# One v load per attention tile, its keys split into even and odd columns, with biased scores in a ring of their own

## The chip, the cores and the metric

The kernel runs on one core of one Trainium2 chip. The metric is the device time of one execution in microseconds; below it is the median of several runs. One more execution was taken by the hardware profiler; all rows come from that one.

## The reference

One layer of a vision model on x of shape 2 x 256 x 56 x 56. Each pixel is a token of 256 channels, 6272 tokens in all.

```
x = x + conv(layernorm_over_channels(x))         # neighbourhood attention, 8 heads of 32, window 7 x 7
t = tokens(x);  t = t + ffn(layernorm(t))        # 8 experts of 256-1024-256, the best 2 per token

q, k, v = xh @ w_qkv.T + b_qkv                   # q times 32 ** -0.5
attn[pixel, i, j] = q[pixel] . k[row0 + i, col0 + j] + rpb[head, ...]     # window's start clipped at the border
a = softmax(attn over the 49 keys)
out = sum(a * v over the 49 keys) @ w_proj.T + b_proj
```

The order in which a pixel's keys are listed is free, as long as scores, probabilities and v rows use the same one.

## The kernel before

Three stages follow each other on the core. Stage A (`stage_a`) normalises x, computes q, k and v and stores them to scratch memory: q and k as `qk_hi` and `qk_lo` (a float16 and its remainder), v as `v_rows`, one row of 520 float16 values (1040 bytes) per token with value and remainder. Its outputs pass through the tiles `h_o_hi`, `h_o_lo` and `h_v_sb`. Stage B (`stage_b`, lines 620 to 992) is the attention. Stage C (`routed_experts`) projects, adds, picks experts and runs them.

Stage B works in tiles of 8 x 8 pixels. A tile's 64 queries see a patch of 14 x 14 = 196 keys (`KR`, `KCOL`, `KEYS`); masks and bias rows take out what lies beyond a pixel's own window. An image has 7 bands of 7 tiles. The 14 tiles of one band in both images form a `pair`; a pair's first half is image 0 (s = 0), its second image 1. Heads are taken two together on the 128 lanes (64 queries of head a, 64 of head b), two such head pairs (u = 0, 1) a step, and two steps a tile (`SPT`). So there are 28 steps in a pair and 196 in the stage. The order of the work is written out by hand; step k of each engine does, with fixed lags:

- TensorE: scores of step k into `ps_s` (line 777); behind waits, transposes of the probabilities of step k - 6 (line 791) and the values product of step k - 8 (line 809). At a tile's first values step it waits for `o_free` (a free output bank, from VectorE) and then for `v_in[t]` (lines 799 to 802).
- VectorE: bias, scale and running minimum of the negated score in one operation for each u (line 852), from `ps_s` to the ring `s_sb` of 7 slots (`RING`) and to `neg_max`; in every other step the casts of two steps' probabilities to float16 (line 871, lag 2); for a tile the reciprocal of the sums and the normalised output (lines 878 and 886, lag 10), and the release of `v_free` and `o_free` (lag 11).
- ScalarE: two exponentials, in place in `s_sb` (line 930), and the copy of the transposed probabilities out of PSUM (line 961, lag 5). It also issues the stores of the outputs (line 691) and two of each half's key loads (line 121).
- GpSimd: the remainder of the float16 probabilities (line 984), two steps at a time.
- SyncE: only issues DMAs, in program order (lines 712 to 730). For each tile it waits for `v_free` and issues the loads of v for the same column seven tiles on (`load_values`, lines 137 to 141). After the second tile of a half it also waits for `qk_used` and issues `load_half`, the keys and queries of that half for the next band: four key loads and six query loads (lines 117 to 128), in the outer bands a mask too.

A tile's v lies in `h_v` as [98 partitions, 7 columns of tiles, 2, 520]: the 196 keys of the patch are cut into its upper and its lower seven rows (`KC_ROWS` = 7), each 98 keys, one on each partition, and each half is one DMA. The transposes take the probabilities in the same two halves of 98 (`n * CK`), and the values product multiplies half m with `v_st[:, t, m]`. Probabilities are in the order (row, column).

Of the kernel before, what the change touches and what calls it, by code (L numbers as in the profile page):

```python
# [6 lines left out]
F32 = mybir.dt.float32  # L7
# [5 lines left out]
ACT = mybir.ActivationFunctionType  # L13
# [13 lines left out]
KR, KCOL = QR + WIN - 1, QC + WIN - 1  # L27
KEYS = KR * KCOL
# [3 lines left out]
GROUPS = TOKENS // BAND  # L32
TPG = BAND // QT
TILES = TOKENS // QT
KC_ROWS = KR // 2
CK = KC_ROWS * KCOL
MODC = 24
NEG = -30000.0
BIAS_R, BIAS_C = KR + HALF * 2, KCOL + HALF * 2
# [35 lines left out]
def key_col(t):  # L75
    return min(max(QC * t - HALF, 0), W - KCOL)
# [59 lines left out]

def load_values(queue, ht, v_rows, s, t, r0):
    grid = v_rows.rearrange("(b h w) c -> b h w c", b=B, h=H)
    for j in range(2):
        queue.dma_start(ht["v"][:, t, j, :], grid[s, bass.ds(r0 + j * KC_ROWS, KC_ROWS), key_col(t):key_col(t) + KCOL, :]  # L140
                        ).then_inc(ht["v_in"][t], 16)


def stage_a(nc, x, wqkv, bqk, brow, rpb, w1, ident, rpb_pad, rpb_cols, qk_hi, qk_lo, v_rows, bias, w1s, ht, q_mask, k_mask,
# [480 lines left out]
def stage_b(nc, qk_hi, qk_lo, v_rows, bias, q_mask, k_mask, ident16, attn, x, wproj, wg, bg, ident, consts, tri,  # L625
# [6 lines left out]
    with ExitStack() as c:  # L632
# [4 lines left out]
            return c.enter_context(nc.semaphore(name))  # L637

        K2 = 2 * KEYS
        RING = 7  # L640
        LANES = 2 * TQ
        PVW = 2 * HD + 2

# [1 line left out]
        s_sb = sb("b_s", [LANES, RING, K2], F32)  # L645
# [3 lines left out]
        neg_max = sb("b_neg_max", [LANES, RING, 2], F32)  # L649
# [6 lines left out]
        ident_in, q_mask_in, band_in, v_in = (ht[n] for n in ("ident_in", "q_mask_in", "band_in", "v_in"))  # L656
# [3 lines left out]
        p_ok = sem("b_p_ok")  # L660
# [19 lines left out]
        STEPS = TP * SPT  # L680
        CAST_LAG, T_LAG, EVAC_LAG, V_LAG = 2, 6, 5, 8
        NORM_LAG, FREE_LAG, STORE_LAG = 10, 11, 12

        def earlier(k, lag, first):

# [12 lines left out]
        with nc.Block() as block:  # L698
# [60 lines left out]
            @block.tensor  # L759
            def _(pe):  # L760
                pe.wait_ge(ident_in, 16)
                pe.wait_ge(clear, 1)
                pe.wait_ge(q_mask_in, 32)
                pe.sem_inc(o_free, 2)

                def scores(j, opens):

                    s, t = j // SPS, j // SPT % COLS
                    if j == 0 and opens:
                        pe.wait_ge(ht["first_in"], 13 * 16)  # L770
                    elif j % SPS == 0:
                        pe.wait_ge(band_in[s], 13 * 16)
                        pe.sem_inc(band_in[s], -13 * 16)  # L773
                    for u in range(2):
                        hp = 2 * (j % SPT) + u
                        for rows, q, k in ((128, q_st1, k_st1), (96, q_st2, k_st2)):
                            mm = pe.matmul(ps_s[:, j % 4, u * KEYS:(u + 1) * KEYS],  # L777
                                           q[0:rows, s, hp].rearrange("p h (q t) -> p t (h q)", t=COLS)[:, t, :],
                                           k[0:rows, s, hp, :].rearrange("p (r w) -> p r w", w=W
                                                                         )[:, :, key_col(t):key_col(t) + KCOL],  # L780
                                           start=q is q_st1, stop=q is q_st2)
                    mm.then_inc(s_ok, 1)
                    return j % SPS == SPS - 1

                def transposes(j):

                    for u in range(2):
                        for half in range(2):
                            for n in range(2):
                                m = 4 * u + 2 * half + n  # L790
                                last = pe.transpose(ps_p[:, j % 2, m * LANES:(m + 1) * LANES],  # L791
                                                    p16[:, j % RING, half * K2 + u * KEYS + n * CK:][:, 0:128], id_b[:, :])
                    last.then_inc(t_ok, 1)

                def values(j, signals=()):
                    n = j // SPT
                    t = n % COLS
                    if j % SPT == 0:
                        pe.wait_ge(o_free, 1)
                        pe.sem_inc(o_free, -1)  # L800
                        pe.wait_ge(v_in[t], 32)
                        pe.sem_inc(v_in[t], -32)  # L802
                    for u in range(2):
                        hp = 2 * (j % SPT) + u
                        terms = [(m, half, part) for m in range(2) for half, part in ((0, 0), (0, 1), (1, 0))]
                        for i, (m, half, part) in enumerate(terms):
                            width = 2 * HD if part else PVW
                            at = hp * VW + part * PVW
                            last = pe.matmul(ps_o[:, n % 2, hp * PVW:hp * PVW + width], pt_sb[:, j % 4, 4 * u + 2 * half + m, :],  # L809
                                             v_st[:, t, m, at:at + width], start=i == 0, stop=i == len(terms) - 1)  # L810
                            if u == 0 and i < len(signals):
                                last.then_inc(signals[i], 1)
                    if j % SPT == SPT - 1:
                        last.then_inc(o_ok, 1)

                def pair(first, last):
                    used = {q: 0 for q in (lo_ok, pt_ok)}

                    def take(q):
                        used[q] += 1  # L820
                        pe.wait_ge(q, used[q])

                    for k in range(STEPS + (V_LAG if last else 0)):
                        tr, va = (earlier(k, lag, first) for lag in (T_LAG, V_LAG))
                        if tr is not None and tr < STEPS:
                            take(lo_ok)
                        if first and 4 <= k < T_LAG:
                            pe.wait_ge(m_ok, 2 * (k - 4) + 2)
                        band_done = scores(k, first) if k < STEPS else False
                        if va is not None:  # L830
                            take(pt_ok)
                        if tr is not None and tr < STEPS:
                            transposes(tr)
                        if va is not None:
                            values(va, (qk_used, qk_used2) if band_done else ())
                    for q, n in used.items():
                        pe.sem_inc(q, -n)

                pair(True, False)
                with pe.Fori(1, BANDS - 1):  # L840
                    pair(False, False)
                pair(False, True)

            @block.vector
            def _(dve):
                dve.wait_ge(clear, 1)

                def bias_and_max(j, u, off):
                    t, hp = j // SPT % COLS, 2 * (j % SPT) + u
                    y, xx = off + WIN - 1, key_col(t) - t * QC + WIN - 1  # L850
                    dve.wait_ge(s_ok, j + 1)
                    dve.tensor_tensor_reduce(  # L852
                        out=s_sb[:, j % RING, u * KEYS:(u + 1) * KEYS].rearrange("p (r w) -> p r w", w=KCOL),
                        in0=ps_s[:, j % 4, u * KEYS:(u + 1) * KEYS].rearrange("p (r w) -> p r w", w=KCOL),
                        in1=bias[:, hp, y:y + KR, xx:xx + KCOL], scale=-1.0, scalar=3.0e38, op0=ALU.add, op1=ALU.min,
                        accum_out=neg_max[:, j % RING, u:u + 1]).then_inc(m_ok, 1)

# [3 lines left out]
                def pair(off, first, last):  # L861
# [34 lines left out]
                        dve.sem_inc(o_free, 1)  # L896

                    for k in range(STEPS + (FREE_LAG + 1 if last else 0)):
                        if k < STEPS:
                            bias_and_max(k, 0, off)  # L900
                        n = tile_of(earlier(k, FREE_LAG, first))
                        if n is not None:
                            release(last and k >= FREE_LAG and n >= TP - SP_TILES)
                        if k < STEPS:
                            bias_and_max(k, 1, off)
                        n, ca = tile_of(earlier(k, NORM_LAG, first)), earlier(k, CAST_LAG, first)
                        if n is not None:
                            invert(n)
                        if ca is not None and ca < STEPS and ca % 2:
                            cast(ca - 1)  # L910
                            cast(ca)
                        if n is not None:
                            normalise(n)
# [10 lines left out]
            def _(act):  # L924
                act.activation(warm[:, :], op["eps"][:, :], ACT.Exp)

                def exponential(j, u):
                    act.wait_ge(m_ok, 2 * j + u + 1)
                    p = s_sb[:, j % RING, u * KEYS:(u + 1) * KEYS]
                    act.activation(p, p, ACT.Exp, bias=neg_max[:, j % RING, u:u + 1], scale=-1.0).then_inc(p_ok, 1)  # L930

                def store(r, n, h):
                    if h == 0:
# [1140 lines left out]
```

## Time and profile before

| | us |
|---|---|
| median of 3 runs | 1150.71 |
| lowest and highest | 1150.48, 1154.35 |
| span of the profiled execution | 1203.5 |
| stage B in it, first to last bias operation | 161.5 to 431.6 |
| busy in the whole span: TensorE, VectorE, ScalarE, GpSimd | 1081.0, 734.4, 748.2, 722.9 |

The page names no time of the profiled execution beside its span, so the span stands for it; it lies 52.8 us over the median. Three stages follow each other, so shares of the whole span say little about one of them. How the rows are read: a timeline row gives start, duration, engine and line, operation, tiles written and read, and in brackets the idle time before it and what ended that. PE is TensorE's matmul, DVE is VectorE, ACT is ScalarE, POOL is GpSimd, SPq is the queue of SyncE. The prefix `b_` marks stage B's tiles, `h_` those that stages A and B share.

### The profile page before, as it was taken

How to read it: one execution, taken by the hardware profiler on the slowest of the kernel's cores; microseconds unless marked ns; L12 is line 12 of the kernel's file. 1: busy time of each engine (PE TensorE's matmuls, PEld its weight loads, DVE VectorE, ACT ScalarE, POOL GpSimd, SP SyncE). 2: the span in 40 equal slices, each digit the busy share in tenths (PEclk: the TensorE clock that was granted, in tenths of full speed). 3: DMA queues.
4: the chain of work that ended last, by engine and by line, in shares of the span. 5: the costliest groups of instructions: out<-in, count | busy, mean ns of one | idle time of the engine just before them, and what ended most of it. 6: DMA issues, size and time to landing. Idle time of an engine off the chain costs nothing. (4 is left out here: it accounts for less than half of the span.)

```text
span 1203.5 us, 36681 instructions
## 1 busy us (share of the span) xinstructions
PE 1081.0 (90%) x11665; PEld 947.0 (79%) x11665; DVE 734.4 (61%) x2676; ACT 748.2 (62%) x1776; POOL 722.9 (60%) x782
## 2 busy tenths in 40 slices
PE   4898879998999979777669999999999999999995
PEld 2666669898989968666557888888888888888985
DVE  7887878899889856555646754444444444444341
ACT  3666578898889855334357655555555555555862
POOL 6323356676666633655656766666666666666574
PEclk9999989999989989777769999999999999999998
DMA  6889898787878747666746745433343444353423
GB/s 178 245 245 268 235 250 206 197 204 193 201 183 207 193 108 240 222 196 210 211 153 179 164 66 74 57 52 55 52 56 56 56 50 52 52 122 56 113 33 36
DMA packets 199420, 172.22 MB, mean 143 GB/s; under 512 B 74990, under 2 KB 189470, under 8 KB 198886
## 3 DMA queue, kind: packets, MB, share of 16 engines
q1 hardware_dynamic: 158198, 127.79, 40.0%
q0 software_dynamic: 21984, 31.18, 14.9%
q10 hardware_dynamic: 19104, 11.52, 4.5%
q8 instruction: 77, 1.26, 0.4%
q14 instruction: 57, 0.47, 0.1%
HBM read 94.61 MB, written 63.58 MB: 131 GB/s over the span
## 5 line engine op out<-in xcount | busy, mean ns | idle before, releaser
L1551 ACT ACTIVATE c_xn<-ce_ps,keep_b 128x256 f16<-128x256 f32 x392 | 201.7, 515 | 216.6 <-PE ce_ps L1393 216.3
L1407 PE MATMUL ce_ps<-w2s,c_xn 128*128 x1696 | 282.1, 272 | 0.0
L1882 DVE TENSOR_TENSOR c_x<-c_xt,c_xn 128x256 f16<-128x256 f32 x424 | 183.1, 435 | 161.0 <-ACT c_xt L1551 137.2
L984 POOL TENSOR_TENSOR b_p<-b_s,b_p 128x392 f16<-128x392 f32 x196 | 178.9, 933 | 97.4 <-DVE b_p L871 85.0
L1407 PE MATMUL ce_ps<-w2s,c_x 128*128 x848 | 231.1, 273 | 0.0
L1393 PE MATMUL ce_ps<-o_a_attn,w1s 128*128 128x256 f16 x1968 | 222.2, 273 | 1.9 <-DVE c_x L1882 1.9
L1393 PEld LDWEIGHTS ce_ps<-o_a_attn,w1s 128*128 x1968 | 185.3, 98 | 32.1 <-issue 2.7
L1551 ACT ACTIVATE c_xt<-ce_ps,keep_b 128x256 f32<-128x256 f32 x392 | 204.1, 521 | 0.0
L1407 PEld LDWEIGHTS ce_ps<-w2s,c_xn 128*128 128x128 f16 x1696 | 164.1, 98 | 22.0 <-issue 0.2
L1595 POOL DMA_INDIRECT out<-c_xs,o_a_attn x90 | 146.8, 1632 | 49.2 <-issue 19.9
L930 ACT ACTIVATE b_s<-b_s,b_neg_max 128x196 f32<-128x196 f32 x392 | 159.0, 459 | 0.3 <-DVE b_neg_max L852 0.2
L1571 POOL DMA_INDIRECT slots<-c_xs,c_slot x98 | 100.9, 1030 | 96.3 <-DVE c_slot L1715 70.4
L852 DVE CUSTOM_DVE_ANT_1 b_s<-b_ps_s,bias 128x196 f32<-128x196 f32 x392 | 130.8, 358 | 25.3 <-PE b_ps_s L777 22.2
L961 ACT COPY b_pt<-b_ps_p 98x512 int32<-98x512 int32 x196 | 114.5, 584 | 34.8 <-PE b_ps_p L791 26.4
L791 PE MATMUL b_ps_p<-h_ident,b_p 128*128 128x128 f16 x1568 | 123.7, 223 | 1.2 <-POOL b_p L984 1.0
L777 PE MATMUL b_ps_s<-h_k,h_q 128*128 128x196 f16 (+1 forms) x784 | 116.8, 274 | 7.3 <-PEq L773 3.1
L1603 POOL TENSOR_SCALAR c_xs<-c_xs,e_gate 128x256 f32<-128x256 f32 x102 | 100.6, 1000 | 37.5 <-DVE c_xs L1899 35.4
L809 PE MATMUL b_ps_o<-h_v,b_pt 98*128 98x66 f16 (+1 forms) x2352 | 107.0, 195 | 16.1 <-PEq L802 16.0
L791 PEld LDWEIGHTS b_ps_p<-h_ident,b_p 128*128 128x128 f16 x1568 | 106.9, 100 | 2.5 <-POOL b_p L984 1.2
L809 PEld LDWEIGHTS b_ps_o<-h_v,b_pt 98*128 98x128 f16 x2352 | 93.2, 99 | 17.9 <-issue 17.9
L1899 DVE SCALAR_TENSOR_TENSOR c_xs<-ce_ps,o_x 128x512 f32<-128x512 f32 x49 | 33.9, 691 | 109.2 <-PE ce_ps L1407 100.2
L1407 PEld LDWEIGHTS ce_ps<-w2s,c_x 128*128 128x128 f16 x848 | 82.9, 98 | 9.1
(195 smaller groups left out, 1771.3 us busy)
## 6 DMA issues: line engine op xcount, KB each, us to landing
h_v<-v_rows SPq DMA_DIRECT2D x196, 99.5 KB
a_w_in<-in_w SPq DMA_DIRECT2D x16, 512.0 KB, 4.6
c_w_in<-in_w SPq DMA_DIRECT2D x16, 512.0 KB
v_rows<-h_v_sb SPq DMA_DIRECT2D x14, 455.0 KB, 7.7
a_x<-in_x SPq DMA_DIRECT2D x14, 448.0 KB, 6.1
qk_hi<-h_o_hi SPq DMA_DIRECT2D x14, 448.0 KB, 5.2
qk_lo<-h_o_lo SPq DMA_DIRECT2D x14, 448.0 KB, 7.4
attn<-o_a_attn ACTq DMA_DIRECT2D x192, 32.0 KB, 5.1
```

Source lines behind the costliest of these rows:

```text
L777: mm = pe.matmul(ps_s[:, j % 4, u * KEYS:(u + 1) * KEYS], q[0:rows, s, hp].rearrange("p h (q t) -> p t (h q)", t=COLS)[:, t, :], k[0:rows, ...
L791: last = pe.transpose(ps_p[:, j % 2, m * LANES:(m + 1) * LANES], p16[:, j % RING, half * K2 + u * KEYS + n * CK:][:, 0:128], id_b[:, :])
L809: last = pe.matmul(ps_o[:, n % 2, hp * PVW:hp * PVW + width], pt_sb[:, j % 4, 4 * u + 2 * half + m, :], v_st[:, t, m, at:at + width], star ...
L852: dve.tensor_tensor_reduce(out=s_sb[:, j % RING, u * KEYS:(u + 1) * KEYS].rearrange("p (r w) -> p r w", w=KCOL), in0=ps_s[:, j % 4, u * KE ...
L930: act.activation(p, p, ACT.Exp, bias=neg_max[:, j % RING, u:u + 1], scale=-1.0).then_inc(p_ok, 1)
L961: act.copy(pt_sb[:, ev % 4, :, :].rearrange("p m q -> p (m q)").bitcast(I32), ps_p[0:CK, ev % 2, :].bitcast(I32)).then_inc(pt_ok, 1)
L984: pool.tensor_tensor(p16[:, m % RING, K2:2 * K2], s_sb[:, m % RING, :], p16[:, m % RING, 0:K2], ALU.subtract).then_inc(lo_ok, 1)
L1393: mm = pe.matmul(ps_h[:, hc % 4, 0:ST], w1s[:, bass.ds(e, 1), w, a:a + 128].rearrange("p a n -> p (a n)"), rows_of_tile(m, 2 * p + k), sta ...
L1407: mm = pe.matmul(ps_y[:, s, h * C:(h + 1) * C], g[:, s, hc, h * 128:(h + 1) * 128], w2s[:, bass.ds(experts[h], 1), w, a:a + C].rearrange(" ...
L1551: last = act.activation(dst, ps_h[:, hc % 4, 0:ST], ACT.Gelu, bias=b1_sb[:, bass.ds(e * HC + hc, 1)], scale=1.0 / WSCALE)
L1595: pool.indirect_dma_start(out=out, out_offset=bass.IndirectOffsetOnAxis(ap=at_token, axis=0), in_=y_f[:, n % 4, h, :], in_offset=None, com ...
L1882: dve.tensor_tensor(g_lo[:, s, hc, :], gf[:, hc % 4, :], g_hi[:, s, hc, :], ALU.subtract).then_inc(gs_ok, 1)
```

## The change

- `load_values` issues one DMA instead of two. The patch's 14 columns are seen as 7 pairs; partition (row, pair) receives the even and the odd column's v, which lie side by side in memory (2080 bytes). `h_v[:, t, 0]` now holds the 98 keys of even columns, `h_v[:, t, 1]` those of odd ones. `CK` stays 98.
- TensorE waits for 16 instead of 32 on `v_in[t]`.
- Bias and maximum write their scores, still in the order (row, column), to a new ring of four slots (`RAW`), which lies in `h_o_hi`, a tile of stage A, read as float32 (`biased`).
- The exponential reads a slot with stride two, first the 98 even columns and then the 98 odd ones, and writes to `s_sb` side by side. Casts, remainders, transposes and values product are as before.
- Before VectorE's first and third step it waits for stage A's two last stores out of `h_o_hi`.

```diff
--- before.py
+++ after.py
@@ -32,8 +32,7 @@
 GROUPS = TOKENS // BAND
 TPG = BAND // QT
 TILES = TOKENS // QT
-KC_ROWS = KR // 2
-CK = KC_ROWS * KCOL
+CK = KR * KCOL // 2
 MODC = 24
 NEG = -30000.0
 BIAS_R, BIAS_C = KR + HALF * 2, KCOL + HALF * 2
@@ -136,9 +135,9 @@
 
 def load_values(queue, ht, v_rows, s, t, r0):
     grid = v_rows.rearrange("(b h w) c -> b h w c", b=B, h=H)
-    for j in range(2):
-        queue.dma_start(ht["v"][:, t, j, :], grid[s, bass.ds(r0 + j * KC_ROWS, KC_ROWS), key_col(t):key_col(t) + KCOL, :]
-                        ).then_inc(ht["v_in"][t], 16)
+    w0 = key_col(t)
+    pairs = grid[s, bass.ds(r0, KR), w0:w0 + KCOL, :].rearrange("r (w j) c -> r w (j c)", j=2)
+    queue.dma_start(ht["v"][:, t, :, :].rearrange("p j c -> p (j c)"), pairs).then_inc(ht["v_in"][t], 16)
 
 
 def stage_a(nc, x, wqkv, bqk, brow, rpb, w1, ident, rpb_pad, rpb_cols, qk_hi, qk_lo, v_rows, bias, w1s, ht, q_mask, k_mask,
@@ -637,7 +636,7 @@
             return c.enter_context(nc.semaphore(name))
 
         K2 = 2 * KEYS
-        RING = 7
+        RING, RAW = 7, 4
         LANES = 2 * TQ
         PVW = 2 * HD + 2
 
@@ -681,6 +680,13 @@
         CAST_LAG, T_LAG, EVAC_LAG, V_LAG = 2, 6, 5, 8
         NORM_LAG, FREE_LAG, STORE_LAG = 10, 11, 12
 
+        raw = ht["o_hi"][:, :, :, :].rearrange("p s m n -> p s (m n)").bitcast(F32)
+
+        def biased(j, u):
+
+            i, at = j % RAW, (j % 2) * K2 + u * KEYS
+            return raw[:, i // 2, at:at + KEYS]
+
         def earlier(k, lag, first):
 
             return k - lag if k >= lag else (None if first else k - lag + STEPS)
@@ -798,8 +804,8 @@
                     if j % SPT == 0:
                         pe.wait_ge(o_free, 1)
                         pe.sem_inc(o_free, -1)
-                        pe.wait_ge(v_in[t], 32)
-                        pe.sem_inc(v_in[t], -32)
+                        pe.wait_ge(v_in[t], 16)
+                        pe.sem_inc(v_in[t], -16)
                     for u in range(2):
                         hp = 2 * (j % SPT) + u
                         terms = [(m, half, part) for m in range(2) for half, part in ((0, 0), (0, 1), (1, 0))]
@@ -850,7 +856,7 @@
                     y, xx = off + WIN - 1, key_col(t) - t * QC + WIN - 1
                     dve.wait_ge(s_ok, j + 1)
                     dve.tensor_tensor_reduce(
-                        out=s_sb[:, j % RING, u * KEYS:(u + 1) * KEYS].rearrange("p (r w) -> p r w", w=KCOL),
+                        out=biased(j, u).rearrange("p (r w) -> p r w", w=KCOL),
                         in0=ps_s[:, j % 4, u * KEYS:(u + 1) * KEYS].rearrange("p (r w) -> p r w", w=KCOL),
                         in1=bias[:, hp, y:y + KR, xx:xx + KCOL], scale=-1.0, scalar=3.0e38, op0=ALU.add, op1=ALU.min,
                         accum_out=neg_max[:, j % RING, u:u + 1]).then_inc(m_ok, 1)
@@ -896,6 +902,8 @@
                         dve.sem_inc(o_free, 1)
 
                     for k in range(STEPS + (FREE_LAG + 1 if last else 0)):
+                        if first and k in (0, 2):
+                            dve.wait_ge(ht["stored_hi"][k // 2], 16)
                         if k < STEPS:
                             bias_and_max(k, 0, off)
                         n = tile_of(earlier(k, FREE_LAG, first))
@@ -926,8 +934,9 @@
 
                 def exponential(j, u):
                     act.wait_ge(m_ok, 2 * j + u + 1)
-                    p = s_sb[:, j % RING, u * KEYS:(u + 1) * KEYS]
-                    act.activation(p, p, ACT.Exp, bias=neg_max[:, j % RING, u:u + 1], scale=-1.0).then_inc(p_ok, 1)
+                    p = s_sb[:, j % RING, u * KEYS:(u + 1) * KEYS].rearrange("p (m k) -> p m k", m=2)
+                    act.activation(p, biased(j, u).rearrange("p (k m) -> p m k", m=2), ACT.Exp,
+                                   bias=neg_max[:, j % RING, u:u + 1], scale=-1.0).then_inc(p_ok, 1)
 
                 def store(r, n, h):
                     if h == 0:
```

## Rows read from the trace of the kernel before

**Rows 1.** One line's instructions (ns min/median/max, first and last start): bias and maximum.
```profile
L852 DVE CUSTOM_DVE_ANT_1 b_s<-b_ps_s,bias x392: 348/361/365, 161.5 to 431.6; 128x196 f32<-128x196 f32 x196
```

**Rows 2.** Stretches, busy us by engine (instructions), clock, DMA share, GB/s.
```profile
240.00:280.00 40.00, 37.95 (x734) 37.53 (x732) 38.05 (x198) 36.41 (x90) 27.39 (x30) 1.00 0.80 197
280.00:320.00 40.00, 36.47 (x686) 36.05 (x683) 35.57 (x187) 34.79 (x86) 26.07 (x29) 0.96 0.78 193
161.50:431.60 270.10, 249.19 (x4564) 245.37 (x4562) 242.35 (x1253) 237.05 (x582) 175.03 (x192) 0.95 0.80 195
```

**Rows 3.** Timeline of VectorE: start, us, engine line op, what, count.
```profile
250.36 0.63 DVE L871 CAST b_p<-b_s 128x392 f16<-128x392 f32 x2
...
252.93 0.63 DVE L871 CAST b_p<-b_s 128x392 f16<-128x392 f32 x2
```

**Rows 4.** Timeline of TensorE in two stretches.
```profile
294.22 0.53 PE L809 MATMUL b_ps_o<-h_v,b_pt 98*128 98x66 f16 x12 [1.77 <-PEq L802]
...
303.12 0.59 PE L777 MATMUL b_ps_s<-h_k,h_q 128*128 128x196 f16 x4
...
305.61 0.59 PE L777 MATMUL b_ps_s<-h_k,h_q 128*128 128x196 f16 x4
```

**Rows 5.** Timeline of ScalarE.
```profile
302.16 0.57 ACT L961 COPY b_pt<-b_ps_p 98x512 int32<-98x512 int32 x1
...
305.69 0.59 ACT L961 COPY b_pt<-b_ps_p 98x512 int32<-98x512 int32 x1
```

**Rows 6.** Timeline of GpSimd.
```profile
251.07 1.82 POOL L984 TENSOR_TENSOR b_p<-b_s,b_p 128x392 f16<-128x392 f32 x2 [0.75 <-DVE b_p L871]
```

**Rows 7.** Waits from 172 to 440 us: in total, times, longest.
```profile
DVE b_s L852 <- PE b_ps_s L777: 20.0, 18, 2.6
...
PE b_ps_o L809 <- PEq L802: 16.0, 11, 2.6
...
PE b_ps_s L777 <- PEq L773: 3.1, 1, 3.1
```

**Rows 8.** Stretches behind the longer stalls.
```profile
218.70:222.10 3.40, 3.35 (x40) 3.33 (x41) 1.27 (x6) 1.00 (x3) 0.50 (x1) 0.51 0.49 165
...
351.80:358.70 6.90, 6.25 (x71) 6.16 (x72) 3.02 (x16) 2.58 (x6) 2.24 (x3) 0.51 0.48 159
```

**Rows 9.** Timeline of SyncE's issues.
```profile
267.20 13.54 SPq L140 DMA_DIRECT2D h_v<-v_rows  x14
280.94 0.48 SPq L117 DMA_DIRECT2D h_k<-qk_hi  x1
...
286.35 14.18 SPq L140 DMA_DIRECT2D h_v<-v_rows  x14
```

**Rows 10.** Issues of the v loads (ns min/median/max).
```profile
L140 SPq DMA_DIRECT2D h_v<-v_rows x196: 737/775/1569, 151.9 to 427.1; - x196
```

**Rows 11.** Issues of the key loads of one kind.
```profile
L117 SPq DMA_DIRECT2D h_k<-qk_hi x26: 316/430/1134, 163.9 to 397.4; - x26
```

**Rows 12.** ScalarE's stores of the outputs in stage B: us from issue to landing.
```profile
DMA to landing us min/median/max: 1.8/5.1/8.2
```

**Rows 13.** Stage A's stores of h_o_hi to landing, the last one, VectorE at step 2.
```profile
DMA to landing us min/median/max: 4.7/5.2/9.7
...
156.43 0.60 SPq L250 DMA_DIRECT2D qk_hi<-h_o_hi  x1
...
162.78 0.36 DVE L852 CUSTOM_DVE_ANT_1 b_s<-b_ps_s,bias 128x196 f32<-128x196 f32 x1
```

**Rows 14.** ScalarE's exponential, two casts with and without stride, and a long operation.
```profile
L930 ACT ACTIVATE b_s<-b_s,b_neg_max x392: 442/460/496, 161.9 to 432.0; 128x196 f32<-128x196 f32 x196
...
L443 ACT CAST h_o_hi<-a_ps_q x28: 511/532/541, 24.2 to 153.8; 128x448 f16<-128x448 f32 x28
...
L445 ACT ACTIVATE h_o_hi<-a_ps_q,a_b_qk x28: 634/645/653, 25.1 to 155.0; 128x448 f16<-128x448 f32 x28
...
L433 ACT ACTIVATE a_w_in<-a_w_in x16: 1041/1060/1112, 21.1 to 152.4; 128x1024 f32<-128x1024 f32 x16
```

## The prediction

> **What bounds the kernel now.** The change lies in the attention stage alone, so I first find that stage in the page's slices and groups and then ask, engine by engine, which one sets its pace. It runs from the first biased scores on VectorE at 161.5 us to the last at 431.6 [rows 1]: 270.1 us for 196 steps, 1.38 us a step. The stretches show three engines over 85% busy in it, with TensorE's clock full in one and below full in the next [rows 2]. No busy share decides between them, so each engine's own pace is read where nothing holds it up.
>
> VectorE: two steps (one tile) from cast to cast are 250.36 to 252.93, that is 2.57 us without an idle gap: 1.285 us a step [rows 3]. TensorE at full clock: from the scores at 303.12 to those at 305.61 two steps take 2.49 us, 1.245 us a step [rows 4]. ScalarE: from the copy at 302.16 to the third after it at 305.69 it needs 3.53 us, 1.177 us a step with two exponentials, the copy and a store's issue in it [rows 5]. GpSimd is busy 1.82 us in each 2.57 [rows 6]. So VectorE alone would need 195.5 x 1.285 = 251.2 us, and the stage takes 18.9 us more.
>
> Where they go is in the waits: TensorE idles 16.0 us in 11 places at the values step, released by line 802, behind the waits for o_free and for v (of the two it is v: o_free comes from VectorE, which in those gaps has done its work and is idle too), and 3.1 us once at line 773, the wait for a half's keys and queries. VectorE's own idle time says the same from the other side: 20.0 us in 18 places, waiting for scores [rows 7]. After the longer of these stalls the clock is at the lower of its two levels (1.2 instead of 2.4 GHz): 0.51 from 218.7 to 222.1 and from 351.8 to 358.7, the first and the longest of four after stalls at v [rows 8]. There 3.4 us hold 40 matmuls where at full clock 734 in 40 us [rows 2] make 62.
>
> Why v is late: SyncE issues back to back. From 267.20 it spends 13.54 us on 14 v loads (0.97 us each, 0.775 us of it the instruction), then 5.4 us on the keys and queries of a half (280.94 to 286.35), then again 14 v loads [rows 9, 10]. That is 19.0 us for seven tiles, and seven tiles of VectorE are 18.0 us, of TensorE 17.4. The queue is the slowest thing in the stage. It falls behind, and the v load that stands behind a half's load comes too late once in seven tiles: one such stall is 1.77 us, at 294.22 [rows 4], for a load issued in the run that begins at 286.35.
>
> **The change, part by part.**
> *Half the v loads.* 196 issues become 98, and two runs of 1040 bytes become one of 2080. The trace has no load of this form. Bounds for the instruction: 0.32 us, the shortest key load, and 1.57, twice the present one, since its source has 14 rows where each of the two had 7 [rows 10, 11]. I take 0.775, the row with the same 98 partitions, so the pitch stays 0.97. Then seven tiles cost SyncE 7 x 0.97 + 5.4 = 12.2 us against VectorE's 18.0, and it waits for v_free instead of being waited for. It stays hidden up to a pitch of (18.0 - 5.4) / 7 = 1.8 us. At the lower bound nothing more is won: hidden is hidden.
>
> *The transfer itself.* The DMA engines are 0.80 busy on average over the stage [rows 2], so their queues matter too: the bytes are the same, the packets half as many. Here a rule of the Trainium skill can be weighed (DMA: Bandwidth & Descriptors, "Why a DMA increments its semaphore by 16 and not by 1"): a transfer is spread over the largest number up to 16 that divides the slowest dimension of both sides. By it the old load (7 rows, 98 partitions) uses 7 engines and the new one (14 rows, 98 partitions) 14. With even spreading the 0.80 leaves room already; by the rule the seven would be above that mean and the new form relieves them. No row here shows the DMA engines one by one. Either way the load gets no slower, and the sum is the same; the rule only speaks against rival 3.
>
> *Does the late v load come in time?* After the half's load is issued (5.4 us), v for the third tile is issued at once. The slot is freed three steps after its values (lags 8 and 11) and used again 14 steps later, so 11 steps of 1.285 us, 14.1 us, are left. No row has the landing of a v load; the stores of this stage, on the same DMA engines, land in 5.1 us in the median and 8.2 at most [rows 12]. 5.4 + 1 + 5.1 = 11.5 us is in time; with 8.2 it is 14.6, half a microsecond late. I take the median and count the 11 stalls as gone, and with them the low clock behind them; at the upper end seven to eleven stalls of 0.5 us would stay. What is late next is VectorE, at 1.285 us a step: TensorE's 1.245 can't be reached, as VectorE also gives back the output banks (o_free, one step ahead of their use) and so holds TensorE to its own pace.
>
> *VectorE's new output.* Bias and maximum write the same 196 values to another buffer; 0.36 us each as now [rows 3]. No wait is added in the loop: before step k the casts have already waited for the exponentials of step k-4, the last reader of that slot of four. The two waits added at the start are for stores of stage A. The second, before step 2's scores, concerns the store issued at 156.43; such stores land in 4.7 us at the least, 5.2 in the median, 9.7 at the most [rows 13], so 161.1 to 166.1, and step 2's first operation starts at 162.78 [rows 13]. Bounds 0 and 3.3 us; I take 0, the median. Queued behind it are VectorE's following operations, for which ScalarE's exponentials wait.
>
> *The exponential with stride two.* It is 0.460 us now [rows 14]. Nearest rows: the cast at line 443 reads 448 PSUM values with stride eight in 0.532, the one at line 445 reads as many side by side, with a bias, in 0.645 [rows 14]; stride costs nothing there. Reading SBUF with a stride isn't in the trace. From 1060 ns for 1024 values and 460 for 196 one value costs 0.725 ns [rows 14]. Bounds: 0.44, today's shortest, and 0.60, with each value at double price. I take 0.46. ScalarE has 1.285 - 1.177 = 0.108 us a step to spare, so up to 0.054 us more per exponential is free.
> The Trainium skill (SBUF — State Buffer, "Door 1: The DMA port swizzle", the note on cachelines) says that SBUF reads need at least two hits per 16-byte line for full rate and slow down below that. Stride two in float32 has exactly two where stride one has four, so by it 0.46 stays, but on the very edge of the rule. The trace has no such read that could test it; past that edge lies the first rival.
>
> *TensorE, GpSimd, copies, casts.* The same shapes and counts; even and odd columns only change which keys meet.
>
> *The sum, in the profiled execution.* 18.9 us over VectorE's pace. At the start something stays: the 3.1 us wait at line 773 is for keys that lie behind v loads and other traffic. With two v loads fewer ahead (1.9 us) I halve it, 1.5 us, and keep 0.9 us for slow clock behind it. 18.9 - 2.4 = 16.5 us, so the span goes from 1203.5 to 1187. The timed runs' median is 1150.71, 52.8 us below the profiled span, for which the page gives no other time; I scale by 0.956 to 15.8 and, as tracing may lengthen the very transfers that stall, take 15: **1135.7 us**.
>
> **Rivals.**
> 1. *ScalarE becomes the bound (slower).* Each of 392 exponentials pays 0.142 us for the stride. ScalarE then needs 1.177 + 0.284 = 1.461 us a step, 285.6 us in all, 15.5 more than today: 1166. It is slower than before from 0.102 us more per exponential on. For it: ScalarE is nearly full (34.79 of 40 us busy with stalls, 36.41 without) [rows 2]. Against it: line 443. Chance 0.09.
> 2. *The queue stays the bound.* The new load's issue costs double (14 source rows): pitch 1.94 with two gaps, 19.0 us for seven tiles, as now: 1150. For it: v loads are already twice as dear to issue as key loads with more runs [rows 10, 11], so something in the shape is paid for. Chance 0.10.
> 3. *Part of it.* The stall behind a half's load remains, shortened, because the transfers and not the issues hold it (DMA 0.80 busy): half of 16 us, 1143. Also the case where untraced runs stall less. Chance 0.17.
> 4. *More than all of it.* TensorE's pace is reached: 195.5 x 1.245 = 243.4, 26.7 us less, 1125. Rows 3 speak against it. Chance 0.04.
> The forecast itself has the remaining 0.60.
>
> **How the numbers follow.** The forecast's own range is 1131 to 1140 (19 us gained to 11). The range for 8 in 10 reaches up over rival 3 and into rival 2, to 1151, and down to 1129; rival 1 and most of 4 lie outside. About 0.5%, 5.8 us, is what a measurement of this kernel can tell from no change. Faster by more: forecast, rival 4 and most of rival 3, 0.77. Within: rival 2 and the rest of 3, 0.13. Slower: rival 1 and what I don't see, 0.10.
>
> **What would show it.** Right: no wait at the v line in the stage beyond a microsecond or two, gaps on SyncE before its v loads, cast to cast 2.57 us throughout, first to last bias operation in 251 to 254 us, clock 1.00 in the stage, exponentials at 0.46. Rival 1 shows in exponentials over 0.51 and VectorE waiting less for TensorE than ScalarE is waited for; rival 2 in v issues of 1.5 us; rival 3 in remaining waits for v with SyncE idle. The prediction is wrong if the stage isn't shorter by 10 us or more, or if the time goes elsewhere, for instance into the stage that follows.

## The result, and the profile after

The changed kernel takes 1133.2 us (median of 4 runs, 1132.16 to 1135.75), the kernel before 1151.63 (now 4 runs, 1150.48 to 1154.35). The ratio is 0.9837, with a 95% interval of 0.9817 to 0.9856: 18.4 us less. The profiled execution of the changed kernel took 1132.93 us, its span is 1131.1.

Where the gain lies is seen in one line of the trace, bias and maximum, whose first and last start bound the attention stage (columns as in [rows 1]):

```profile
L858 DVE CUSTOM_DVE_ANT_1 h_o_hi<-b_ps_s,bias x392: 347/360/364, 163.4 to 415.3; 128x196 f32<-128x196 f32 x196
```

The stage takes 251.9 us instead of 270.1 [rows 1], 18.2 us less: all but 0.2 us of the gain. In stretches (busy us of TensorE, its weight loads, VectorE, ScalarE, GpSimd, each with its instructions, then granted clock, DMA share and GB/s):

```profile
163.40:415.30 251.90, 247.71 (x4564) 241.23 (x4562) 240.80 (x1254) 240.51 (x581) 174.94 (x192) 0.98 0.84 208
...
240.00:280.00 40.00, 39.74 (x747) 38.90 (x743) 38.59 (x203) 38.67 (x94) 28.10 (x31) 1.00 0.84 212
...
415.30:1131.10 715.80, 676.71 (x6230) 590.20 (x6229) 364.70 (x1116) 418.17 (x1050) 485.48 (x525) 0.97 0.51 112
```

Against [rows 2] the stage does the same 4564 matmuls, VectorE is busy as long as before (240.80 us to 242.35), and the granted clock is 0.98 instead of 0.95. In the middle VectorE has 203 instructions in 40 us where it had 198 and 187.

The waits, from 172 to 415 us (in total, times, longest):

```profile
DVE h_o_hi L858 <- PE b_ps_s L783: 1.7, 3, 0.9
```

VectorE waited 20.0 us for scores in 18 places [rows 7]; now 1.7 in 3. TensorE's two rows of [rows 7], 16.0 us at v and 3.1 at the keys, have no counterpart left. The stage from 172 to 420 us seen from the queue of SyncE:

```profile
SPq L140 <- DVEq L901: 77.0, 56, 2.4
```

Now the queue waits, 77.0 us in all, for `v_free` from VectorE; in the kernel before the same view had 8.0 us in 12 places. Its timeline (start, duration, issue, count):

```profile
253.29 0.34 SPq L116 DMA_DIRECT2D h_k<-qk_hi  x1
...
258.58 12.44 SPq L140 DMA_DIRECT2D h_v<-v_rows  x7
271.21 0.39 SPq L116 DMA_DIRECT2D h_k<-qk_hi  x1
...
276.87 12.49 SPq L140 DMA_DIRECT2D h_v<-v_rows  x7
```

A half's load is still 5.3 us (253.29 to 258.58). The seven v loads behind it stretch over 12.4 us because each waits for its slot, not because they need the time. The two instructions that changed their form:

```profile
L140 SPq DMA_DIRECT2D h_v<-v_rows x98: 802/816/1202, 153.7 to 410.0; - x98
...
L938 ACT ACTIVATE b_s<-h_o_hi,b_neg_max x392: 452/480/535, 163.9 to 415.7; 128x196 f32<-128x196 f32 x196
```

And VectorE's timeline, cast to cast:

```profile
283.70 0.63 DVE L877 CAST b_p<-b_s 128x392 f16<-128x392 f32 x2
...
286.27 0.63 DVE L877 CAST b_p<-b_s 128x392 f16<-128x392 f32 x2
...
288.84 0.63 DVE L877 CAST b_p<-b_s 128x392 f16<-128x392 f32 x2
```

2.57 us for two steps, exactly the pace of [rows 3], now without the stalls between.

### The profile page after: what moved, and what is told of

Its sections match the earlier page's. It is cut to its first block and busy times, and to the rows that moved or that the text cites. A ratio compares the mean times of both kernels' runs of the same rounds, so it can differ in the third digit from the quotient of the medians.

```text
span 1131.1 us, 36473 instructions
## 1 busy us (share of the span) xinstructions
PE 1055.8 (93%) x11665; PEld 923.4 (82%) x11665; DVE 732.6 (65%) x2676; ACT 751.0 (66%) x1776; POOL 725.4 (64%) x782
## 5 line engine op out<-in xcount | busy, mean ns | idle before, releaser
L1604 POOL DMA_INDIRECT out<-c_xs,o_a_attn x90 | 150.4, 1671 | 49.0 <-issue 19.9
L938 ACT ACTIVATE b_s<-h_o_hi,b_neg_max 128x196 f32<-128x196 f32 x392 | 167.3, 483 | 0.3 <-DVE b_neg_max L858 0.3
L858 DVE CUSTOM_DVE_ANT_1 h_o_hi<-b_ps_s,bias 128x196 f32<-128x196 f32 x392 | 130.7, 358 | 8.8 <-PE b_ps_s L783 4.7
L797 PE MATMUL b_ps_p<-h_ident,b_p 128*128 128x128 f16 x1568 | 120.9, 220 | 1.0 <-POOL b_p L993 1.0
L797 PEld LDWEIGHTS b_ps_p<-h_ident,b_p 128*128 128x128 f16 x1568 | 103.4, 98 | 2.8 <-POOL b_p L993 1.2
L815 PE MATMUL b_ps_o<-h_v,b_pt 98*128 98x66 f16 (+1 forms) x2352 | 103.6, 193 | 1.2 <-issue 0.9
L815 PEld LDWEIGHTS b_ps_o<-h_v,b_pt 98*128 98x128 f16 x2352 | 89.9, 97 | 2.2 <-issue 1.6
```

The lines of the kernel that those rows point to most:

```text
L858: dve.tensor_tensor_reduce(out=biased(j, u).rearrange("p (r w) -> p r w", w=KCOL), in0=ps_s[:, j % 4, u * KEYS:(u + 1) * KEYS].rearrange(" ...
L938: act.activation(p, biased(j, u).rearrange("p (k m) -> p m k", m=2), ACT.Exp, bias=neg_max[:, j % RING, u:u + 1], scale=-1.0).then_inc(p_o ...
L1604: pool.indirect_dma_start(out=out, out_offset=bass.IndirectOffsetOnAxis(ap=at_token, axis=0), in_=y_f[:, n % 4, h, :], in_offset=None, com ...
```

## The experiments

Two theories stood against each other. Theory A: the number of issues on SyncE set the stage's pace, and halving it is the gain. Theory B: the transfer did, through its wider source (14 rows a DMA instead of 7) or its longer runs. Beside them: that the ring or the stride matters, and that VectorE is what bounds the stage now. Diffs are against the changed kernel; a line of "..." stands for omitted lines.

**before_again.** The kernel before once more, for a second profile on the chip of the next three.

> The kernel before, unchanged, profiled once more. The first profile of it has a span of 1203.5 us where the timed runs take 1151; that of the changed kernel has 1131.1 where the timed runs take 1133. If the attention stage is what I read (270.1 us, 16.0 us of waits for v in 11 places), it comes out again within 2 us, and the surplus of some 50 us lies in the stage behind it, which I expect 50 us shorter here. If the stalls were an accident of that one execution, the attention stage is nearer 252.

It took 1150.91 us with a span of 1149.1; the stage lasted 271.8 us, the waits for v 16.9 us in 9 places. Both lie within 2 us of the first trace, as expected. So the stalls of the first trace belong to the kernel. What doesn't is the surplus of 52.8 us in its span. The stretch behind the stage in the first trace of the kernel before:

```profile
431.60:1203.50 771.90, 702.55 (x6230) 610.38 (x6229) 365.41 (x1116) 418.51 (x1050) 482.81 (x525) 0.93 0.48 104
```

and in this second one:

```profile
433.80:1149.10 715.30, 678.30 (x6231) 591.60 (x6229) 364.89 (x1116) 418.05 (x1050) 489.57 (x525) 0.97 0.51 112
```

The first execution took 56.6 us longer there, at a lower granted clock, and none in the attention stage. What lowered the clock in that one execution stays open.

**two_issues.** The new layout and the new exponential, but v comes in two DMAs, even and odd columns, 14 rows each.

```diff
-    pairs = grid[s, bass.ds(r0, KR), w0:w0 + KCOL, :].rearrange("r (w j) c -> r w (j c)", j=2)
-    queue.dma_start(ht["v"][:, t, :, :].rearrange("p j c -> p (j c)"), pairs).then_inc(ht["v_in"][t], 16)
+    for j in range(2):
+        half = grid[s, bass.ds(r0, KR), w0:w0 + KCOL, :].rearrange("r (w j) c -> r w j c", j=2)[:, :, j, :]
+        queue.dma_start(ht["v"][:, t, j, :], half).then_inc(ht["v_in"][t], 16)
...
-                        pe.wait_ge(v_in[t], 16)
+                        pe.wait_ge(v_in[t], 32)
```

> The changed kernel, but each tile's v in two DMAs again, one of the even and one of the odd columns: 14 source rows and 98 partitions each, runs of 1040 bytes, 196 issues as before. Queue theory (SyncE's issues set the pace): the pitch of a v issue stays near 1 us, seven tiles cost 14 x 1.0 + 5.4 = 19 us again, VectorE's first to last bias operation takes 266 to 271 us and the time is that of the kernel before, 1148 to 1152. Transfer theory (the DMA engines were too slow with seven source rows): these loads are spread like the new one, so the stage stays at 252 us and the time at 1133 to 1136.

Measured: 1154.12 us, ratio 1.0003 (0.9978 to 1.0028), stage 160.7 to 433.8, 273.1 us, each some 2 us above what the queue theory expected. The whole gain is gone. Its waits at v (in total, times, longest):

```profile
PE b_ps_o L816 <- PEq L809: 19.4, 10, 3.2
```

and SyncE's timeline, which has no gap here, with the step of TensorE that waits for the first load of the row at 269.70:

```profile
249.48 14.72 SPq L141 DMA_DIRECT2D h_v<-v_rows  x14
264.44 0.34 SPq L116 DMA_DIRECT2D h_k<-qk_hi  x1
...
269.70 14.11 SPq L141 DMA_DIRECT2D h_v<-v_rows  x14
...
274.33 0.53 PE L816 MATMUL b_ps_o<-h_v,b_pt 98*128 98x66 f16 x12 [2.19 <-PEq L809]
```

Seven tiles and the load of a half take the queue 20.2 us (249.48 to 269.70) against VectorE's 18.0. The 14 rows alone bring nothing, then; either the issues or the run length does it.

The same rows tell how fast a v load is. Where TensorE stands at the wait for v, its next matmul starts when the load has landed. From the start of the tile's first issue to that matmul it is 4.6 us here (269.70 to 274.33), and 4.6 to 6.2 in all ten such stalls. In the kernel before, with seven rows a DMA, it was 7.9 us (286.35 in [rows 9] to 294.22 in [rows 4]), and 7.3 to 10.3 in nine stalls. So the 14-row form lands sooner, and none of that reached the end: the load is late because it is issued late.

**extra_issues.** The changed kernel with one more tiny DMA beside each v load: same shape, but 16 bytes a run instead of 2080, into a tile that nothing reads. TensorE waits for both.

```diff
     queue.dma_start(ht["v"][:, t, :, :].rearrange("p j c -> p (j c)"), pairs).then_inc(ht["v_in"][t], 16)
+    queue.dma_start(ht["few"][:, t, :], pairs[:, :, 0:8]).then_inc(ht["v_in"][t], 16)
...
-                        pe.wait_ge(v_in[t], 16)
+                        pe.wait_ge(v_in[t], 32)
```

> The changed kernel with 98 more DMAs on SyncE, one behind each v load, of the same 14 rows and 98 partitions but of 16 bytes a run (1.6 KB in all); TensorE waits for both. The bytes and the spread of the v loads stay those of the change, only the issues are as many as before. Queue theory: seven tiles cost SyncE 14 x 1.0 + 5.4 = 19.4 us again, waits for v of 15 us or more, first to last bias operation 266 to 273 us, time 1148 to 1155. If it is the DMA engines' load that made v late and not the issuing: stage 252 to 255 us, 1133 to 1137.

Measured: 1151.01 us, ratio 0.9992 (0.9966 to 1.0018), stage 268.7 us. The wait at v is back:

```profile
PE b_ps_o L817 <- PEq L810: 20.0, 11, 3.4
```

The timeline of SyncE shows what the tiny load costs; the last row is the step of TensorE that waits for the load at 267.01:

```profile
267.01 0.85 SPq L141 DMA_DIRECT2D h_v<-v_rows  x1
...
271.06 0.82 SPq L141 DMA_DIRECT2D h_v<-v_rows  x1
271.98 0.82 SPq L142 DMA_DIRECT2D h_few<-v_rows  x1
273.00 0.81 SPq L141 DMA_DIRECT2D h_v<-v_rows  x1
273.92 0.81 SPq L142 DMA_DIRECT2D h_few<-v_rows  x1
274.92 0.82 SPq L141 DMA_DIRECT2D h_v<-v_rows  x1
...
273.64 0.53 PE L817 MATMUL b_ps_o<-h_v,b_pt 98*128 98x66 f16 x12 [1.43 <-PEq L810]
```

1.5 KB or 199 KB, the issue is 0.82 us and the pitch 0.97. The big loads still have their runs of 2080 bytes and their 14 rows, and the gain is gone all the same. Theory A holds in this: 196 issues are enough to lose everything, whatever they carry. Nor do the 98 tiny transfers delay the others. The stores of 32 KB that ScalarE issues in the same stretch land sooner than in the kernel before (172 to 265 us, median us to landing, first extra_issues, then the kernel before):

```profile
attn<-o_a_attn ACTq DMA_DIRECT2D x64, 32.0 KB, 3.1
...
attn<-o_a_attn ACTq DMA_DIRECT2D x63, 32.0 KB, 5.3
```

And from the start of its issue to TensorE's next matmul a stalled v load takes 6.6 us here (267.01 to 273.64), 5.7 to 7.6 in all eleven stalls, nearly always less than in the kernel before.

**seven_engines.** One DMA per tile, same bytes and runs, but the source is walked pair of columns by pair, so that its slowest dimension is 7 instead of 14. The v rows so come to other partitions than the probabilities of their keys; the amount of work is the same.

```diff
-    pairs = grid[s, bass.ds(r0, KR), w0:w0 + KCOL, :].rearrange("r (w j) c -> r w (j c)", j=2)
+    pairs = grid[s, bass.ds(r0, KR), w0:w0 + KCOL, :].rearrange("r (w j) c -> w r (j c)", j=2)
```

> The changed kernel with the same single load of 98 partitions and 2080 bytes, but its source walked pair by pair (7 pairs, then 14 rows) in place of row by row: the slowest source dimension is 7 again. The v rows so land on other keys' partitions, which changes values and no work. Queue theory: 98 issues, so nothing comes back, stage 252 us, 1133 us. Transfer theory (spread over seven engines is what made v late): waits for v come back, 5 us or more, the stage 257 to 270, the time 1138 to 1151.

Measured: 1142.25 us, ratio 0.9902 (0.9869 to 0.9934), stage 262.9 us. Between two fifths (by the ratios) and half (by the times) of the gain is lost, though the issues are as few and even cheaper (0.775 us in the median, as in [rows 10], not 0.816). All stalls over 1 us lie in the stage's first 100 us, as TensorE's timeline shows (start, duration, what, and in brackets the idle time before it; the last two rows are a v load's issue, the first of six, and the step that waits for it):

```profile
183.22 0.83 PE L783 MATMUL b_ps_s<-h_k,h_q 128*128 128x196 f16 x4 [4.13 <-PEq L779]
...
204.22 0.53 PE L815 MATMUL b_ps_o<-h_v,b_pt 98*128 98x66 f16 x12 [2.73 <-PEq L808]
...
250.06 10.20 SPq L140 DMA_DIRECT2D h_v<-v_rows  x6
...
262.33 0.53 PE L815 MATMUL b_ps_o<-h_v,b_pt 98*128 98x66 f16 x12 [2.45 <-PEq L808]
```

That load is issued right behind a half's load, with no gap between them, and TensorE goes on 12.3 us later (250.06 to 262.33); in the four stalls at v it is 10.1 to 12.3 us. The transfers beside it land later too (issues, KB each, median us to landing). From 172 to 265 us in seven_engines:

```profile
attn<-o_a_attn ACTq DMA_DIRECT2D x58, 32.0 KB, 5.2
h_q<-qk_hi SPq DMA_DIRECT2D x16, 112.0 KB, 8.0
...
h_k<-qk_hi ACTq DMA_DIRECT2D x8, 196.0 KB, 8.6
```

and in the changed kernel, same stretch:

```profile
h_q<-qk_hi SPq DMA_DIRECT2D x20, 112.0 KB, 5.7
attn<-o_a_attn ACTq DMA_DIRECT2D x67, 32.0 KB, 4.0
...
h_k<-qk_hi ACTq DMA_DIRECT2D x10, 196.0 KB, 5.3
```

The key and query loads land later in seven_engines, by 1.6 and 1.4 times. For the stores this pair of traces is not enough: in after_again, the changed kernel once more, they take 5.2 us in the same stretch, where its key and query loads take 5.8 and 5.9.

How the loads are spread can be worked out too, since the trace has the start and the duration of every packet. Counted from 172 to 400 us, the packets of v in flight at once are most often 7 in seven_engines and 7 in the kernel before, and more than 8 in 2% and 3% of the time in which any is in flight. In the changed kernel they are most often 13, and more than 8 in 69% of it; in two_issues it is 45%, in extra_issues 59%.

So theory B has a share: with 98 issues the transfer's form decides over two fifths to half of the gain, and it does so at the stage's start, where the DMA engines of the changed kernel are busiest (0.92 of the time from 165 to 265 us, 0.79 from there to 415). The edit changes the order of addresses too. But the kernel before and two_issues both walk their source row by row, and they differ in packets in flight and in landing in the same way, so the spread alone is enough for late loads; whether the order adds to it in seven_engines stays open.

**ring_only.** The kernel before with the ring alone: old loads, old key order, exponential side by side out of the ring. The diff is against the kernel before.

```diff
...
-                        out=s_sb[:, j % RING, u * KEYS:(u + 1) * KEYS].rearrange("p (r w) -> p r w", w=KCOL),
+                        out=biased(j, u).rearrange("p (r w) -> p r w", w=KCOL),
...
                     p = s_sb[:, j % RING, u * KEYS:(u + 1) * KEYS]
-                    act.activation(p, p, ACT.Exp, bias=neg_max[:, j % RING, u:u + 1], scale=-1.0).then_inc(p_ok, 1)
+                    act.activation(p, biased(j, u), ACT.Exp,
+                                   bias=neg_max[:, j % RING, u:u + 1], scale=-1.0).then_inc(p_ok, 1)
```

> The ring of biased scores alone: bias and maximum write to the new ring and the exponential reads from it, but side by side, and v is loaded in two halves of seven rows as before, 196 issues. If the gain comes from the loads: stage 268 to 271 us, waits for v of some 16 us, time as the kernel before (1149 to 1153), exponentials 0.46 us. If the ring had a part of its own in it (VectorE and ScalarE no longer writing the same buffer): under 1145.

Measured: 1151.81 us, ratio 0.9996 (0.9971 to 1.0022), stage 271.8 us as in before_again. The ring by itself gives and costs nothing.

**side_by_side.** The changed kernel, but the exponential reads its slot side by side, so that probabilities and v rows are in different orders; the work is the same.

```diff
-                    act.activation(p, biased(j, u).rearrange("p (k m) -> p m k", m=2), ACT.Exp,
+                    act.activation(p, biased(j, u).rearrange("p (m k) -> p m k", m=2), ACT.Exp,
```

> The changed kernel with the exponential reading the ring side by side in place of stride two, so that keys meet other keys' v rows and only values change. The exponential took 0.480 us in the median with the stride and 0.458 to 0.460 in the kernels without it. If the stride is what costs: 0.460 again. As VectorE sets the pace, the stage stays at 252 us and the time at 1133, within 2 us. If ScalarE's 392 x 0.02 us were on the path: 4 to 8 us less.

Measured: 1136.35 us, ratio 0.9854 (0.9817 to 0.989), stage 253.2 us. No faster than the changed kernel (3 us over it, where 2 us either way was expected; the intervals overlap), although each exponential is:

```profile
L938 ACT ACTIVATE b_s<-h_o_hi,b_neg_max x392: 442/459/506, 165.3 to 418.5; 128x196 f32<-128x196 f32 x196
```

The stride costs 0.480 - 0.459 = 0.02 us, 0.04 a step, and none of it reaches the end.

**less_vector.** The changed kernel with one of the two normalising operations of a tile left out: one operation on 128 lanes takes the first head's columns for both, and the second head's are not normalised.

```diff
-                        for h in range(2):
-                            lanes = slice(h * TQ, (h + 1) * TQ)
-                            done = dve.tensor_tensor(
-                                o_sb[lanes, n % COLS], heads(n)[lanes, :, h * HD:(h + 1) * HD],
...
+                        done = dve.tensor_tensor(
+                            o_sb[:, n % COLS], heads(n)[:, :, 0:HD],
...
```

> The changed kernel with one of the two normalising operations of each tile left out: one operation over all 128 lanes writes the first head's columns, so the second head's output is not its own. VectorE has 0.29 us less work in two steps, 2.28 us. If VectorE sets the pace of the attention stage after the change: the stage falls from 252 us to TensorE's own pace, 195.5 x 1.245 = 243.4, with the start 244 to 246, and the time to 1125 to 1127. If TensorE or ScalarE sets it: 252 and 1133.

Measured: 1122.34 us, ratio 0.9753 (0.9718 to 0.9787), stage 241.8 us, 10.1 less than in the changed kernel, and 2 to 3 us below what was expected of both. The middle of the stage:

```profile
240.00:280.00 40.00, 40.00 (x785) 39.85 (x783) 36.93 (x198) 39.78 (x99) 29.76 (x33) 1.00 0.89 224
```

TensorE is busy in all of 40 us and ScalarE in 39.78; VectorE falls to 36.93 and waits for scores, 14.2 us in 65 places. So VectorE is what bounds the changed kernel's stage, and the next bound lies 10 us below: TensorE at 241.8 / 195.5 = 1.237 us a step, with ScalarE as good as full beside it.

**one_cast.** A version meant to keep: the two casts of two steps joined into one wherever the ring of seven slots does not wrap, 6 of 7 pairs.

```diff
-                        dve.tensor_copy(p16[:, j % RING, 0:K2], s_sb[:, j % RING, :]).then_inc(hi_ok, 1)
+                        i = j % RING
+                        dve.tensor_copy(p16[:, i:i + n, 0:K2], s_sb[:, i:i + n, :]).then_inc(hi_ok, n)
...
+                    def cast_pair(j):
+                        if (j + 1) % RING:
+                            cast(j, 2)
+                        else:
+                            cast(j)
+                            cast(j + 1)
...
-                            cast(ca - 1)
-                            cast(ca)
+                            cast_pair(ca - 1)
```

> The changed kernel with the casts of two steps made one VectorE operation of 784 values where the two slots of the ring of seven lie side by side, in six of seven pairs. Two casts take 0.63 us now; from their 0.275 us start to start, one of 784 is 0.56 us if half of a cast is fixed cost. VectorE theory: 0.07 us less in six of seven tiles, 84 x 0.07 = 6 us, cast to cast 2.50 us, stage 246 to 248, time 1127 to 1129. If the joined cast holds GpSimd off for longer, or ScalarE's exponentials are waited for, nothing or a loss: 1133 or more.

Measured: 1129.58 us, ratio 0.9802 (0.9772 to 0.9833), stage 248.2 us, a little less of a gain than expected. VectorE's timeline:

```profile
283.90 0.56 DVE L878 CAST b_p<-b_s 128x784 f16<-128x784 f32 x1
...
286.40 0.56 DVE L878 CAST b_p<-b_s 128x784 f16<-128x784 f32 x1
```

0.56 us instead of 0.63 for the pair, and 2.50 us from cast to cast instead of 2.57.

**after_again, one_cast_again.** The changed kernel and one_cast side by side on one chip, unchanged.

> The changed kernel unchanged, on the same chip as the next one. First to last bias operation 250 to 254 us, ratio to the kernel before 0.984 within 0.002.

> The joined casts once more, beside the changed kernel on the same chip, since their two ratios (0.980 and 0.984) came from different chips and their intervals touch. Its stage took 248.2 us where the changed kernel's took 251.9. If that difference is the joined cast's: 3 to 4 us less than the run beside it, ratio near 0.980. If it was the chip: the same time as beside it.

Measured: 1133.73 us, ratio 0.9815 (0.979 to 0.9841), stage 252.7; and 1131.74 us, ratio 0.9792 (0.9767 to 0.9817), stage 249.2. The change's gain repeats on another chip, a little larger than the 0.984 within 0.002 that was expected. The joined casts shorten the stage by 3.5 us in these traces and the time by 2.0, less than the 3 to 4 expected, and the two intervals overlap: a small gain is likely, but the times alone don't show it.

## Why the prediction held, point by point

Forecast 1135.7 us in a range of 1129 to 1151, measured 1133.2. The mechanism stands, with one condition that the prediction left out (third point); of the terms of the sum several missed, and they missed by little.

- *What bounds the kernel before.* The queue of SyncE with its v issues. Shown: two_issues and extra_issues put 98 issues back, each in another way, and each restores the old time (1154.12 and 1151.01 us), although their v loads land sooner after the issue than those of the kernel before.
- *The new load's issue, taken as 0.775 us.* It is 0.816, so the 14 rows cost 0.04 us and not twice the price: rival 2 falls. (Its upper bound, 1.57, is the longest of the present issues; twice the median is 1.55.) The pitch of 0.97 is that of extra_issues' timeline, and 12.2 us of queue work against 18.0 of VectorE is borne out by 77.0 us in which the queue waits: 5.8 us in each of 14 rounds of seven tiles would be 81.
- *"Either way the load gets no slower, and the sum is the same."* The load did get no slower, but the step left out that the gain depends on how it is spread. With the seven-row source of seven_engines the same 98 issues give 1142 us, not 1133: the rest of the queue's relief is eaten by transfers that land late. Rival 3's mechanism, transfers holding what the issues no longer hold, exists, and its price there (9 us) is near the half of 16 that was set for it; the changed kernel escapes it through the form it has. By the rule of the Trainium skill (DMA: Bandwidth & Descriptors, "Why a DMA increments its semaphore by 16 and not by 1") the seven-row load spreads over 7 DMA engines and the 14-row one over 14. The packets in flight agree with it, most often 7 in seven_engines and 13 in the changed kernel.
- *The late load comes in time.* Right: no wait at v is left in the stage. The room was 14.1 - 5.4 = 8.7 us from the start of the load's issue, and 6.1 of it were reckoned (1 for the issue, 5.1 to land). No wait shows the landing in the changed kernel itself; the same loads take 5.7 to 7.6 us in extra_issues, within the room, and those of seven_engines 10.1 to 12.3, outside it. That the stores' landing was a good stand-in is in part luck: it holds for the 14-row form only.
- *VectorE is late next, at 2.57 us a tile.* Right, and shown by less_vector and not only by the row.
- *The wait for stage A's stores at step 2, taken as 0.* The stage from first to last operation is 0.7 us over VectorE's 251.2, so it can't have cost more than that within the stage.
- *The exponential with stride two, taken as 0.460 us.* It is 0.480. The term was mis-sized by 0.02, inside the 0.054 that were free, so the sum didn't feel it (side_by_side). The Trainium skill's note on cachelines (SBUF — State Buffer, "Door 1: The DMA port swizzle") puts two hits per line at full rate. The measurement says nearly: 4% more for the instruction than side by side. The measurement decides.
- *What stays at the start, taken as 2.4 us.* It was 0.7. The 3.1 us wait for the keys was not halved but is gone in this trace; in side_by_side 1.0 us of it is left, in after_again 0.3.
- *Clock 1.00 in the stage.* It was 0.98, with 0.96 in the first 100 us and 1.00 from 265 us on.
- *From the profiled execution to the median.* The factor 0.956 and the further cut from 15.8 to 15 failed: the surplus of 52.8 us lay in stage C, so nothing in the attention stage was to be scaled. Unscaled, 18.9 - 0.7 = 18.2 us, which is what the stage gave; the median gave 18.4. The gain was forecast 3.4 us too small (15 for 18.4): 1.7 from the start, 1.5 from the scaling, 0.2 between trace and median. The time missed by only 2.5 us because the median of the kernel before stood 0.9 us higher in the end, 1151.63 for 1150.71.

The other rivals: ScalarE (rival 1) is near but not the bound; it would have needed 0.102 us more per exponential and pays 0.02. TensorE's pace (rival 4) is real at 1.237 us a step, but only with VectorE out of the way.

## What to carry to other kernels

A queue that issues without a gap is an engine like any other: add up its instructions per round of the loop and set the sum against each engine's own pace; 6% too much there cost 18 us here while every busy share of the page pointed elsewhere. When the fix is to merge transfers, look at two things apart, how many issues are left and how the one that stays is spread: here nothing was gained without fewer issues, and with them some 40 to 50% of the gain hung on the spread. And before a profiled span is scaled to a median, find the stage in which the two differ.

## What was not expected of the hardware

- The issue of a DMA costs by its shape and not by its bytes: 0.82 us for 98 runs of 16 bytes as for 98 runs of 2080 (extra_issues), and 0.775 for 98 runs of 2080 bytes with 7 as the slowest dimension (seven_engines).
- Two loads with the same bytes and runs differ by their slowest dimension. With 7 there, packets are in flight 7 at a time, a late v load takes 10.1 to 12.3 us from issue to use, and query loads beside it land in 8.0 us instead of 5.7; with 14 it is 13 packets and (extra_issues) 5.7 to 7.6 us.
- A strided read of float32 with two hits per 16 bytes costs ScalarE about 0.1 ns a value (0.02 us in 196), small but there.
- One execution of the kernel before spent 56.6 us more than another in stage C at a clock of 0.93 instead of 0.97, with the attention stage unaffected.
